# Perceiver kernel: the fourth key tile of the next batch ahead of the last two turnings

### What is the reference?

```
Q = (query @ W_q.T)   K = (keys @ W_k.T)   V = (values @ W_v.T)      # keys = values = ctx
scores = einsum('bhqd,bhkd->bhqk', Q, K) * scale + bias              # bias: slope * distance
e = exp(scores - max(scores));  attn = e / (1 + sum(e))
out = einsum('bhqk,bhkd->bhqd', attn, V) @ W_o.T
```

### What was edited?

On all three engines that go through the tiles, `k_tile(b + 1, 0, 3)` moves. On TensorE it stood between the weighing of pair 6 and that of pair 7; it now stands ahead of both turnings. On ScalarE and VectorE its eviction stood after both turnings and now stands ahead of them.

```diff
@@ TensorE, next_keys
                     k_tile(b + 1, 0, 2)
+                    k_tile(b + 1, 0, 3)
                     turn_probs(b, 6)
                     turn_probs(b, 7)
                     weigh_values(b, 6)
-                    k_tile(b + 1, 0, 3)
                     weigh_values(b, 7)
@@ ScalarE, next_keys
                     exps(b, 7)
+                    k_tile(0, 3)
                     turn_probs(6)
                     turn_probs(7)
-                    k_tile(0, 3)
```

### Where does the old version spend its time?

One profiled execution on the slowest core, in us unless ns is written; L12 is line 12 of the kernel. 1 busy time (PEld: TensorE's weight loads), 2 busy tenths in 40 slices (PEclk: granted clock), 3 DMA queues, 4 the chain that ended last, 5 costly groups with the idle time before them and its releaser, 6 DMA issues.

```text
span 2271.7 us, 31378 instructions
## 1 busy us (share of the span) xinstructions
PE 1969.0 (87%) x12700; PEld 1174.6 (52%) x12700; DVE 1269.6 (56%) x2351; ACT 1007.7 (44%) x1590; POOL 614.9 (27%) x260
## 2 busy tenths in 40 slices
PE   7989898989898989678979969949999849994996
PEld 3555555545454545333457747724434326652774
DVE  4545554545464546786464434463344589995564
ACT  3453544445444444374216636633114454441673
POOL 3161626353535341000010010000000338882001
PEclk9999999999999999888969989979999969996998
DMA  7020202020202101201157847866793110004995
GB/s 292 1 88 1 88 1 88 1 88 3 86 25 64 44 20 65 121 0 74 75 211 289 345 165 306 348 234 211 257 343 132 39 80 1 1 1 166 348 365 190
DMA packets 78655, 298.50 MB, mean 131 GB/s; under 512 B 6672, under 2 KB 37648, under 8 KB 64992
## 3 DMA queue, kind: packets, MB, share of 16 engines
q1 hardware_dynamic: 65696, 268.71, 31.9%
q10 hardware_dynamic: 10256, 19.40, 2.4%
q0 software_dynamic: 2560, 8.39, 1.1%
HBM read 281.47 MB, written 18.94 MB: 132 GB/s over the span
## 4 chain that ended last, share of the span: by engine, by line
PE 68%; DVE 9%; ACT 8%; DMA 7%; POOL 4%; issue 3%; SPq 1%; ACTq 0%; POOLq 0%; DVEq 0%
PE ps L493 34%; PE ps L776 10%; PE ps L1094 5%; ACT arena L1206 3%; PE ps L1072 3%; DMA wbuf<-in_ctxT 2%; PE ps L583 2%; PE ps L571 2%; PE ps L935 2%; PE ps L735 2%; POOL arena L1705 2%; DVE arena L1925 2%; PE ps L898 1%; PE ps L599 1%; PE ps L1057 1%
## 5 line engine op out<-in xcount | busy, mean ns | idle before, releaser
L493 PE MATMUL ps<-arena,wbuf 128*128 128x400 f16 (+3 forms) x1872 | 378.5, 356 | 11.4 <-issue 6.8
L493 PE MATMUL ps<-wbuf,arena 128*128 128x512 f16 (+2 forms) x1400 | 348.4, 404 | 5.2 <-DVE arena L1925 4.5
L493 PEld LDWEIGHTS ps<-arena,wbuf 128*128 128x128 f16 (+1 forms) x1872 | 185.9, 103 | 184.7 <-issue 56.6
L1705 POOL TENSOR_TENSOR arena<-arena,cols 128x1601 f32<-128x1601 f32 x64 | 181.4, 2856 | 357.4 <-DVE small L1962 356.8
L1925 DVE SCALAR_TENSOR_TENSOR arena<-ps,arena 128x512 f16<-128x512 f32 (+2 forms) x236 | 140.2, 631 | 225.2 <-ACT arena L1159 225.2
L493 PEld LDWEIGHTS ps<-wbuf,arena 128*128 128x128 f16 (+2 forms) x1400 | 147.5, 109 | 182.7 <-issue 40.6
L1925 DVE SCALAR_TENSOR_TENSOR wbuf<-ps,wbuf 128x400 f16<-128x400 f32 (+3 forms) x256 | 138.2, 576 | 176.6 <-ACT wbuf L1159 175.8
L1159 ACT ACTIVATE wbuf<-ps 128x400 f16<-128x400 f32 (+3 forms) x256 | 121.4, 510 | 199.4 <-PE ps L493 196.4
L1159 ACT ACTIVATE arena<-ps 128x512 f16<-128x512 f32 (+2 forms) x236 | 117.8, 549 | 183.0 <-PE ps L493 182.9
L493 PE MATMUL ps<-arena 128*128 128x512 f16 (+3 forms) x736 | 184.0, 408 | 7.8 <-DVE arena L2077 6.1
L1136 ACT ACTIVATE arena<-ps 128x512 f32<-128x512 f32 (+1 forms) x132 | 84.3, 639 | 238.8 <-PE ps L493 149.6
(11 more groups left out here) (334 smaller groups left out, 3270.2 us busy)
## 6 DMA issues: line engine op xcount, KB each, us to landing
wbuf<-in_wC SPq DMA_DIRECT2D x20, 2052.0 KB, 8.4
wbuf<-in_wC SPq DMA_DIRECT2D x20, 2048.0 KB, 12.1
wbuf<-in_wF SPq DMA_DIRECT2D x15, 2048.0 KB, 8.4
wbuf<-in_ctx SPq DMA_DIRECT2D x48, 512.0 KB, 8.1
arena<-in_ctxT SPq DMA_DIRECT2D x24, 800.0 KB, 10.3
wbuf<-in_wF SPq DMA_DIRECT2D x15, 1024.0 KB, 9.7
wbuf<-in_wB SPq DMA_DIRECT2D x12, 1024.0 KB, 8.8
wbuf<-in_ctxT SPq DMA_DIRECT2D x14, 800.0 KB, 8.1
```

What stands on the lines that cost most here:

```text
L493: mm = nc.tensor.matmul(out(bank), a, b, start=(k == 0), stop=(k == len(pairs) - 1))
L1705: nc.gpsimd.tensor_tensor(a_bias[:, p % 2, :], a_dist, col("slopes")[:, p:p + 1].broadcast_to([P, S2]), ALU.mult).then_inc(bias_made[p % 2 ...
```

### What were the times without the change?

| | |
|---|---|
| runs | 2276.62 us (2275.38 to 2285.76) |
| profiled execution | 2273.48 us, span 2271.7 us |
| granted TensorE clock, mean | 0.927 |
| PE busy | 1969.0 us (87%) |
| DVE busy | 1269.6 us (56%) |
| ACT busy | 1007.7 us (44%) |
| POOL busy | 614.9 us (27%) |

### What did the forecast say?

Batch ends were taken as bound by TensorE waiting for the late context piece, then its half clock. A 0.8 us gain against a 0.5 loss, taken as 0.2, seven times, gave -1.5 us: 2275 us, range 2266 to 2286.

### Faster or slower?

New time over old: 1.0039, so close to no change.

The changed kernel took 2286.60 us (median; 2283.46 to 2293.14) against 2277.76 us before (2269.56 to 2290.44): the ratio is 1.0039, with a 95% interval of 1.0027 to 1.0051. That is 8.9 us slower (6.2 to 11.6), outside the range that was predicted.

What follows compares the result with a forecast made beforehand.

Steps and rivals of the forecast that it cites:

- TensorE could start only 0.8 us sooner: Batch end: the moved key tile's operand is ready at 254.02, the turnings (transposes) started at 254.81; start 0.8 us sooner.
- the tile would take about 4 us: Moved key tile ahead of the turnings: 2.20 us at full clock, estimated about 4 us at half clock, until 258.1.
- the balance: Per batch end: gain of 0.8 against loss of 0.5 us, seven times; a gain of 0.2 taken, -1.5 us in all.
- the evictions would set the end: Batch end: ScalarE evicts first transposes at about 258.9, VectorE ends near 263.6, weighing of pair 7 ends near 264.5.
- the chain of evictions: Batch end: transposes evicted by ScalarE, then VectorE, then weighing of pair 7; end near 264.5 against 264.42 before.
- The size of the chain: Batch end: first eviction about 258.9, VectorE's end near 263.6, then 0.9 us of weighing, to near 264.5.
- The eviction of the transposes: ScalarE at the batch end: first transposes evicted at 256.90 before, now at about 258.9, then at the old pace.
- VectorE was put at 9.6 us: VectorE at the batch end: ended pair 7 at 261.77 before, now ends near 263.6.
- The last weighing was given 0.9 us: TensorE's weighing of pair 7 at the batch end: 0.9 us, from 263.48 to 264.42 before; now ends near 264.5.
- equally earlier: TensorE at the batch end: if only its work counted, earlier start and equally earlier clock rise give 0.8 us a batch.
- The prediction's own case for a slower kernel: Batch ends: half clock lasts 1 us longer, TensorE waits before weighing 7; +1.5 us a batch, about 2287 us; slower: 0.08.
- The rival theory: Experiments' theory 2: tile's old place covered last evictions between weighings; new order 0.7 to 0.9 us a batch slower with filling.

### Why was the prediction wrong?

The forecast was 2275 us (2266 to 2286), no change that could be told; measured were 2286.6 us, a loss of 8.9 us (0.39%).

**The main cause.** TensorE comes out of a wait for a late transfer (5 to 8 us idle at each of seven batch ends) at a granted clock of 0.50, that is 1.2 GHz. Before, the transposes ran in that time, and most of their slowness was hidden: ScalarE was still busy with exponentials for the first 2 us and could not evict them sooner. At four of the seven ends the old order lost nothing to the half clock. The change puts a key tile there, 12 matmuls that take 4.18 us at this clock in place of 2.20, and everything behind it, transposes, evictions and the last weighing, starts late. From the last context piece to the first value tile of the next batch it is 10.90 us on average instead of 10.19. With TensorE kept busy in its wait by dummy matmuls, the changed order took 9.23 us at the six ends where that kept the clock at 1.0, and 10.22 at the one where it did not; the old order took 9.94 at all seven. So the half clock costs the old order 0.25 us and the new one 1.67; the order by itself gains 0.71. The sum, -0.71 + 1.67 - 0.25 = +0.71 us, seven times, makes 5.0 of the 8.9 us. The rest, some 4 us, is not settled: the interval alone allows 6.2 us in all, in the trace the second batch lost 2.0 us to a transfer that came late, as it did in a kernel with the old order, and and in the stages behind stage A, which the change does not touch, the new order took 3 to 12 us longer than the old one in each of three pairs of kernels that differ only in the order, one profiled execution each, which may be chance.

**Right:** that TensorE could start only 0.8 us sooner, since the tile's operand comes from GpSimd just before the exponentials are done (0.73 us by the traces, from the last piece on); that the tile would take about 4 us (4.18); and, in the working but not in the balance, that the evictions would set the end.

**The step that failed** was the balance: "between a gain of 0.8 and a loss of 0.5 us", of which a gain of 0.2 was taken. The two are not bounds of one quantity. The first is what TensorE's work alone would gain, the second what the chain of evictions costs, and the end is set by the later of the two. With the chain alone the forecast would have been a loss: by its own sum an end at 264.5 against 264.42, or 0.1 us (the 0.5 has no working). The traces of the changed kernel show that the chain sets the end: at the second batch end TensorE waits 0.28 us before the first weighing and 0.77 us before the second, both times for VectorE. This step explains 0.3 of the 0.9 us a batch between the forecast (-0.2) and the measured +0.71; the larger part is the next one.

**The size of the chain** was too small as well, in three terms. The eviction of the transposes was put at 258.9 - 254.0 = 4.9 us behind the last piece, and was measured at 262.14 - 256.98 = 5.16: the turnings began when expected, but the first of them took 1.1 us at half clock until ScalarE could evict, where 0.8 had been allowed, and ScalarE idled 0.35 us for them. VectorE was put at 9.6 us and ended at 10.05. The last weighing was given 0.9 us behind it; to the first value tile it was 1.25. It had been read from the end of the key tile before it, which it overlaps: in the kernel before it starts at 263.31 and takes 1.1 us. Together that makes 0.9 us more at this batch end than before (11.30 against 10.42), where 0.1 us was expected.

**Not borne out:** that the clock would rise "equally earlier" with the earlier start. At this batch end it rose 5.7 us behind the last piece (in the window 262 to 263, PEclk 0.65), and before 5.9 (in the window 259 to 260, PEclk 0.55; the prediction read 259.6 there, and the row gives 259.9). Over the seven ends it rose 4.8 us behind the piece on average, and before 5.3, but from 3.1 to 6.1 and from 4.5 to 6.8: the scatter is larger than the 0.73 us in question.

**The prediction's own case for a slower kernel,** with a chance of 0.08, had the half clock last 1 us longer and TensorE wait before the last weighing with no key tile in between, 1.5 us a batch, about 2287 us. The wait came, 0.77 us at each end. The half clock did not last longer: it held for 6.8 us an end on average, 7.3 before. And the ends lost 0.71 us each and not 1.5, so that the total of 2287, next to the measured 2286.6, is partly luck.

**The rival theory,** that the loss is the missing cover between the two weighings at any clock, fell with its own evidence: the wait that it names, 5.4 us in all, is the same in the changed kernel that loses and in two with the same order whose batch ends do not, one with TensorE kept busy and one whose last context piece was loaded earlier. That cover has a value all the same: with the tile moved behind both weighings instead, and the clock at half as before, the kernel took 2282.2 us, 5 us more than before, and a batch end 10.98 us, as much as in the changed kernel. So the loss takes both: the change gives up the cover, and at half clock the new place pays only 0.1 us back.

**Where the time really was.** With the transfer of the last context piece issued ahead of those of positions and masks and of the wait for the biases before them, and nothing else changed, the old order took 2238.2 us, 1.8% less than before, and the new order 2236.6 us. A batch then took 103.1 us in the old order and 102.5 in the new, at full clock throughout.

### What carries over to other kernels?

Behind waits like these TensorE's first work ran at half clock, so ask what stands there: work whose slowness another engine hides was cheap here (0.25 us an end), and a block of matmuls that the chain needs was dear (1.67). Work fills a gap only if its operand is there early in it; here it became ready 0.7 us before the gap ended. Ask also what the moved work covered in its old place. Where two engines' sums give different ends, take the later one and do not average them; and where both begin with the same wait, look first at what ends it: that was worth 1.8% here, and the order 0.6 us in a batch of 103.

### What was not expected of the hardware?

- The granted clock had two levels only in these records, 0.50 and 1.00 (windows in between mix them). In the kernel before it went down 2.3 to 4.6 us after TensorE fell idle, at the second batch end after 4.6 (the last key tile ends at 248.5; PEclk is 1.00 in the window 252 to 253 and 0.54 in the next). With 4.5 us of dummy matmuls in that gap it stayed at 1.00 at six of seven batch ends of one kernel and at four of another. The Trainium skill, "TensorE: Matmul & The Clock Gate", Part 1, says that "the default state is throttled, and activity releases the throttle"; the traces here agree, with 0.50 behind every wait of 5 us or more at a batch end, and 1.00 at all ends where the wait was taken away and at most where it was filled.
- Keeping the clock up did not by itself make the kernel faster: the mean granted clock rose from 0.927 to 0.931 in the profiled executions, and the old order with filling took 2280.6 us against 2278.0 us before (ratio 1.0013, 0.9998 to 1.0028). The half clock at the batch ends costs the old order only 0.25 us each.
- Identical executions differed by more than the effect under study: the kernel before ran from 2269.1 to 2287.7 us in 25 executions on one chip, and the mean granted clock went along, 0.928 in the fastest and 0.920 in the slowest. For a question of 5 us the length between two events in the trace, repeated seven times, decided what the medians could not.
